# Coordinates in four partition bands, one block-diagonal distance product behind the second weighing, and another order of the tail

**Profile.** One profiled execution on the slowest core, in us unless ns is written; L12 is line 12 of the kernel. 1 busy time (PEld: TensorE's weight loads), 2 busy tenths in 40 slices (PEclk: granted clock), 3 DMA queues, 4 the chain that ended last, 5 costly groups with the idle time before them and its releaser, 6 DMA issues. The chain is left out here.

```text
span 622.7 us, 14938 instructions
## 1 busy us (share of the span) xinstructions
PE 566.6 (91%) x4922; PEld 505.7 (81%) x4922; DVE 459.2 (74%) x968; ACT 478.1 (77%) x1550; POOL 469.1 (75%) x338
## 2 busy tenths in 40 slices
PE   3564899999999999999999999999999999999995
PEld 2453888889898888888898888888898888888884
DVE  3683588787887878787887878787887878776444
ACT  2374696969787896969797897969697887959541
POOL 6948186978979696978979696978879696963150
PEclk9869699999999999999999999999999999999998
DMA  6919181826446281926345281917355371900000
GB/s 202 228 59 192 61 179 35 204 63 172 91 132 121 93 177 34 207 63 173 81 143 111 102 168 34 213 58 179 75 151 102 113 140 35 220 20 12 8 20 17
DMA packets 51532, 69.85 MB, mean 112 GB/s; under 512 B 4537, under 2 KB 38992, under 8 KB 47280
## 3 DMA queue, kind: packets, MB, share of 16 engines
q1 hardware_dynamic: 51504, 69.50, 46.1%
HBM read 48.32 MB, written 20.97 MB: 111 GB/s over the span
## 5 line engine op out<-in xcount | busy, mean ns | idle before, releaser
L539 ACT ACTIVATE prob<-prob,minus_max 128x128 f32<-128x128 f32 x512 | 198.2, 397 | 10.9 <-DVE minus_max L779 10.9
L418 POOL TENSOR_TENSOR prob<-prob,neg 128x1024 f32<-128x1024 f32 x64 | 157.9, 2467 | 5.0
L414 POOL TENSOR_TENSOR prob<-adj_t,we 128x1024 f32<-128x1024 f32 x64 | 124.0, 1938 | 14.1 <-PE ps_t L1096 9.4
L539 ACT ACTIVATION_READ_ACCUMULATOR prob<-prob,minus_max 128x1 f32 x512 | 100.2, 196 | 0.0
L779 DVE TENSOR_REDUCE minus_max<-prob 128x8 f32<-128x1024 f32 x64 | 77.7, 1215 | 1.2
L1096 PE MATMUL ps_t<-ident,prob 128*128 128x128 f32 x512 | 69.0, 278 | 2.0 <-ACT probT L550 2.0
L550 ACT ACTIVATE probT<-ps_t 128x512 f32<-128x512 f32 x128 | 69.0, 595 | 0.0
L737 DVE TENSOR_TENSOR prob<-ps_s,prob 128x1024 f32<-128x1024 f32 x48 | 57.8, 1203 | 14.1 <-PE ps_s L1007 14.0
L1096 PEld LDWEIGHTS ps_t<-ident,prob 128*128 128x128 f32 x512 | 57.6, 142 | 8.9 <-issue 3.4
L477 POOL TENSOR_TENSOR late<-ghn,late 128x512 f32<-128x512 f32 x15 | 24.3, 1619 | 39.2 <-issue 36.6
L1108 PE MATMUL ps_s<-probT,v_pad 128*32 128x128 f32 x1024 | 39.2, 278 | 14.9 <-ACT probT L550 14.9
(11 more groups left out here) (217 smaller groups left out, 1731.3 us busy)
## 6 DMA issues: line engine op xcount, KB each, us to landing
Q<-qk_dram SPq DMA_DIRECT2D x64, 256.0 KB, 4.4
qk_dram<-q_split SPq DMA_DIRECT2D x16, 512.0 KB, 2.8
qk_dram<-k_split SPq DMA_DIRECT2D x16, 512.0 KB, 3.5
K<-qk_dram SPq DMA_DIRECT2D x32, 256.0 KB, 7.5
K<-qk_dram SPq DMA_DIRECT2D x64, 128.0 KB, 8.0
xt<-in_x_dram SPq DMA_DIRECT2D x16, 256.0 KB, 4.1
adj_t<-in_adj_dram SPq DMA_DIRECT2D x16, 256.0 KB, 2.7
xr<-in_x_dram SPq DMA_DIRECT2D x16, 256.0 KB, 2.8
```

Source lines behind the costliest of these rows:

```text
L414: gp.tensor_tensor(prob[:, b], adj_t[:, parity, b].unsqueeze(1).broadcast_to([P, H, P]), we[:, :].unsqueeze(2).broadcast_to([P, H, P]), AL ...
L418: gp.tensor_tensor(prob[:, b], prob[:, b], neg[:, b].unsqueeze(1).broadcast_to([P, H, P]), ALU.add).then_inc(edge_made, 1)
L539: last = nc.scalar.activation(prob[:, b, h], prob[:, b, h], ACT.Exp, bias=minus_max[:, b, h:h + 1], accum_out=sums[:, b, h:h + 1])
```

**Starting point.**

| what | value |
|---|---|
| median of 3 runs | 626.69 us (625.87 to 628.23) |
| the profiled execution's own time | 624.51 us |
| its span in the profile | 622.7 us |
| busy: TensorE, ScalarE, GpSimd, VectorE | 566.6, 478.1, 469.1, 459.2 us |
| share of the span, same order | 91%, 77%, 75%, 74% |
| TensorE busy in 272 to 342 us | 68.38 of 70.00 us, granted clock 1.00 |
| VectorE, ScalarE, GpSimd busy there | 56.20, 58.69, 58.95 us |
| ScalarE exponentials L539 | x512, 397 ns mean of one; waited 10.9 us in all for row maxima |
| VectorE row maxima L779 | x64, 1215 ns mean of one |
| ScalarE `c_hi` L646 | x16, idle 52.0 us before it, for VectorE L881 |

**Task.**

```python
h = jnp.maximum(_layernorm(x, axis=-1), 0.0)
# layer 2, on h (called x here):
...                                     # x_conv: 1x1 conv, 17-tap conv, batch norms
s = x @ w_se.T + b_se                   # three coordinates a node
sq = jnp.sum(s * s, axis=-1)
dist = sq[:, :, None] + sq[:, None, :] - 2.0 * jnp.einsum('bnd,bmd->bnm', s, s)
A = jnp.exp(-dist) * mask               # mask is adj
msg = jax.nn.relu(x @ w_msg.T + b_msg)
x_nmp = jnp.einsum('bnm,bmd->bnd', A, msg)
x_in = jnp.concatenate([x_conv, x_nmp], axis=-1)
...                                     # a GRU cell on x_in with state x
```

**Patch.** The coordinate weights are loaded eight times over into 24 rows. Four plain fp32 products per group, each into its own band of 32 partitions, replace the full product of split parts. ScalarE writes two 128x128 forms of the coordinates, VectorE makes `U` and the block-diagonal `V` from them in nine operations, and one 512-column product makes all distances. No DMA copies rows any more. TensorE has the distance product behind `weigh(1)` and `flip(2)`, the `ghn` product ahead of the output transposes, and the message-passing product (`ps_nmp`) behind `weigh(3)`. VectorE multiplies `AT` later, takes `row_max(p, 0)` ahead of `aT`, and writes `y` behind the second layer's moments. ScalarE and GpSimd are reordered as shown.

```diff
-W_V, W_O, W_MSG = range(3)
-(W_C1, W_IR0, W_IR1, W_IZ0, W_IZ1, W_IN0, W_IN1, W_S, W_HR, W_HZ, W_HN, W_TAP) = range(12)
+W_V, W_O, W_MSG, W_S = range(4)
+(W_C1, W_IR0, W_IR1, W_IZ0, W_IZ1, W_IN0, W_IN1, W_HR, W_HZ, W_HN, W_TAP) = range(11)
...
-        ps_adjT, ps_s3, ps_v = bank[4], bank[4], bank[5]
+        ps_adjT, ps_v = bank[4], bank[5]
+        ps_coord, ps_scaled, ps_u, ps_s3 = (bank[7][:, i * P:(i + 1) * P] for i in range(4))
+        ps_v_side = ps_scaled
...
 # SyncE, each step
-                    groups(sp, u_made, t - 1)
-                    sp.dma_start(V[0:3, :, :], U[0:3, :, :]).then_inc(v_rows, 16)
-                    sp.dma_start(V[64:67, :, :], U[32:35, :, :]).then_inc(v_rows, 16)
...
 # GpSimd: rstd1 of t+2 moves from behind edge(t+1, 2) to behind rstd2 of t
-                        if b == (1 if isinstance(t, int) and t == -1 else 2) and has(t + 2):
+                        if b == 1 and isinstance(t, int) and t == -1:
                             rstd(mv1, ve1, rstd1, moments1, var1_made, rstd1_made, t + 2)
...
                 if has(t):
                     rstd(mv2, ve2, rstd2, moments2, var2_made, rstd2_made, t)
+                if has(t + 2) and not (isinstance(t, int) and t == -1):
+                    rstd(mv1, ve1, rstd1, moments1, var1_made, rstd1_made, t + 2)
...
 # ScalarE
-                if has(l):
-                    groups(act, s_full, l)
-                    ...
-                    for row, f in ((0, ACT.Identity), (32, ACT.Square)):
-                        last = nc.scalar.activation(U[row:row + 3, :, :].rearrange("p b n -> p (b n)"),
-                                                    ps_s3[row:row + 3, :], f, bias=se_bias[row:row + 3, :])
-                    last.then_inc(u_made, 1)
...
                     nc.scalar.activation(odd[:, :, :], ps_odd, ACT.Copy).then_inc(odd_made, 1)
+                    groups(act, coord_split, l - 1)
+                    nc.scalar.activation(coord[:, :], ps_s3, ACT.Identity, bias=se_bias[:, :])
+                    groups(act, odd_made, l)
+                    nc.scalar.activation(ps_scaled, ps_s3, ACT.Identity, bias=pick[:, 6:7], scale=pick[:, 4:5]
+                                         ).then_inc(coord_made, 1)
                 copy_probT(0)
...
                 exp(t, 2)
+                copy_probT(1)
+                exp(t, 3)
+                copy_probT(2)
                 if has(l):
                     groups(act, dist_full, l)
                     groups(act, AT_made, l - 1)
                     nc.scalar.activation(near[:, :], ps_dist, ACT.Exp, scale=2.0).then_inc(near_made, 1)
-                copy_probT(1)
-                exp(t, 3)
-                copy_probT(2)
+                copy_probT(3)
...
 # ScalarE then: rden_wide, ghn, aT, n_hi, exp(p, 0), c_hi
 #   (before: n_hi, rden_wide, copy_probT(3), aT, ghn, c_hi, exp(p, 0))
...
 # VectorE
                     add_edge(t, 3)
                     row_max(t, 3)
+                    if has(l):
+                        groups(dve, coord_made, l)
+                        V_.tensor_tensor(ps_coord, coord[:, :], ps_scaled, ALU.mult)
+                        V_.tensor_tensor(coord_hi[:, :], coord[:, :], ps_scaled, ALU.mult).then_inc(coord_split, 1)
+                        groups(dve, coord_split, l)
+                        V_.tensor_scalar(ps_u, ps_coord, kind[:, 1:2], pick[:, 2:3], ALU.mult, ALU.add)
+                        V_.tensor_scalar(ps_v_side, ps_coord, kind[:, 4:5], pick[:, 3:4], ALU.mult, ALU.add
+                                         ).then_inc(coord_picked, 1)
+                        groups(dve, coord_picked, l)
+                        groups(dve, dist_full, l - 1)
+                        V_.scalar_tensor_tensor(U[:, :], coord_hi[:, :].bitcast(F32), pick[:, 0:1], ps_u, ALU.mult, ALU.add)
+                        for b in range(G):
+                            rows = slice(BAND * b, BAND * b + BAND)
+                            last = V_.scalar_tensor_tensor(V[rows, b], coord_hi[rows, :].bitcast(F32), pick[rows, 1:2],
+                                                           ps_v_side[rows, :], ALU.mult, ALU.add)
+                        last.then_inc(uv_made, 1)
                     denominator(t, 2)
...
 # VectorE then: even_sums, out_t, even_columns with denominator(t, 3), AT, moments_1,
 #   add_edge(p, 0), row_max(p, 0), aT, n_lo, x2, moments of x2, y, c_lo, xn2, xn1
 #   (before: AT, out_t, even sums and columns, n_lo, moments_1,
 #   add_edge(p, 0), aT, y, row_max(p, 0), x2, moments of x2, c_lo, xn2, xn1)
...
 # TensorE
-                    groups(pe, adjT_made, l)
-                    product(ps_s3, W(W_S), h2T, h2_lo_made, l).then_inc(s_full, 1)
...
                 scores(t, 3, q)
+                if has(l):
+                    for b in range(G):
+                        last = mm(ps_s3[BAND * b:BAND * b + BAND, :], w_full[:, W_S, 0:BAND],
+                                  h2[:, 1 - q, b * P:(b + 1) * P], start=True, stop=True)
+                    last.then_inc(s_full, 1)
                 flip(0)
...
                 even_taps(0, 5)
-                    for b in range(G):
-                        last = mm(ps_dist[:, b * P:(b + 1) * P], U[:, b], V[:, b], start=True, stop=True)
-                    last.then_inc(dist_full, 1)
                 flip(1)
                 even_taps(5, EVEN_TAPS)
+                    three(ps_ghn, W_HN, h2T, True, True).then_inc(ghn_full, 1)
...
                 weigh(1)
                 flip(2)
                 if has(l):
-                    groups(pe, AT_made, l)
-                    groups(pe, msg_made, l)
-                    for b in range(G):
-                        last = mm(ps_nmp[:, b * P:(b + 1) * P], msg[:, b], AT[:, b], start=True, stop=True)
-                    last.then_inc(nmp_full, 1)
-                pair_taps(0, 3)
-                    three(ps_ghn, W_HN, h2T, True, True).then_inc(ghn_full, 1)
+                    groups(pe, uv_made, l)
+                    mm(ps_dist, U[:, :], V[:, :, :].rearrange("p b n -> p (b n)"), start=True, stop=True
+                       ).then_inc(dist_full, 1)
+                pair_taps(0, 6)
                 flip(3)
+                    scores(p, 0, 1 - q)
+                weigh(2)
+                weigh(3)
...
                     last.then_inc(spread_full, 1)
-                pair_taps(3, 6)
-                    scores(p, 0, 1 - q)
-                weigh(2)
-                weigh(3)
+                if has(l):
+                    groups(pe, AT_made, l)
+                    groups(pe, msg_made, l)
+                    for b in range(G):
+                        last = mm(ps_nmp[:, b * P:(b + 1) * P], msg[:, b], AT[:, b], start=True, stop=True)
+                    last.then_inc(nmp_full, 1)
                 pair_taps(6, EVEN_TAPS)
```

More of the change, by code:

```diff
@@ L49 @@
 EVEN_TAPS, ODD_TAPS = TAPS // 2 + 1, TAPS // 2
-W_V, W_O, W_MSG = range(3)
-(W_C1, W_IR0, W_IR1, W_IZ0, W_IZ1, W_IN0, W_IN1, W_S, W_HR, W_HZ, W_HN, W_TAP) = range(12)
+W_V, W_O, W_MSG, W_S = range(4)
+(W_C1, W_IR0, W_IR1, W_IZ0, W_IZ1, W_IN0, W_IN1, W_HR, W_HZ, W_HN, W_TAP) = range(11)
+COORDS = 3
+COPIES = 8
+BAND = P // G
 W_PAIR = W_TAP + TAPS
@@ L82, in build @@
         w_lo = sb("w_lo", [P, BLOCKS, P], F32R)
-        w_full = sb("w_full", [P, 3, P])
+        w_full = sb("w_full", [P, 4, P])
         qk_hi = sb("qk_hi", [P, 2, HD, H], F32R)
@@ L144, in build @@
         odd_res = sb("odd_res", [P, G, HALF])
-        U = sb("U", [P, G, P])
-        V = sb("V", [P, G, P])
+        band = sb("band", [P, BAND])
+        copy = sb("copy", [P, COPIES])
+        kind = sb("kind", [P, 6])
+        pick = sb("pick", [P, 7])
+        coord = sb("coord", [P, P])
+        coord_hi = sb("coord_hi", [P, P], F32R)
+        U = sb("U", [P, P], F32R)
+        V = sb("V", [P, G, P], F32R)
         msg = sb("msg", [P, G, P])
@@ L201, in build @@
         adj_in = [sem("adj_in0"), sem("adj_in1")]
-        xr_in, v_rows, out_st = sem("xr_in"), sem("v_rows"), [sem("out_st0"), sem("out_st1")]
+        xr_in, out_st = sem("xr_in"), [sem("out_st0"), sem("out_st1")]
         const_made, ident_made, zeros_made = sem("const_made"), sem("ident_made"), sem("zeros_made")
@@ L217, in build @@
         rden_widened = sem("rden_widened")
-        (h2_made, hT_made, h1_made, u_made, msg_made, near_made, v_made, exp_made,
+        (h2_made, hT_made, h1_made, coord_made, msg_made, near_made, v_made, exp_made,
          probT_made, n_hi_made, c_hi_made, ghn_made, aT_made, r_tanh_made, z_tanh_made,
          nn_made) = (sem(n + "_made") for n in (
-             "h2", "hT", "h1", "u", "msg", "near", "v", "exp", "probT", "n_hi", "c_hi",
+             "h2", "hT", "h1", "coord", "msg", "near", "v", "exp", "probT", "n_hi", "c_hi",
              "ghn", "aT", "r_tanh", "z_tanh", "nn"))
@@ L236, in build @@
         msg_added = sem("msg_added")
+        coord_split, coord_picked, uv_made, picks = (
+            sem(n) for n in ("coord_split", "coord_picked", "uv_made", "picks"))
```

(145 more changed lines are left out.)

7 lines of the change are left out of this document (1 added, 6 removed).

**Predicted.** The prediction took VectorE to become the limit, delaying `aT` and so each next step by about 1.0 us: 626.7 + 15 (some 15 steps) - 4, about 638 us, range 616 to 655; slower by over 0.5% had chance 0.60.

**Outcome.** The edit cost 5.0% of the run time.

The changed kernel takes 658.25 us (median of 4 runs, 657.64 to 659.13), 1.050 times the kernel before (95% interval 1.0477 to 1.0524). It is 31 us slower. The profiled execution took 657.64 us, its span 655.8 us.

The account below looks back on a forecast made before the run.

Parts of the forecast that it names:

- TensorE loses about 1.0 us of work a step: Coordinate and distance products on TensorE shrink: about 1.0 us less a step, up to 16 us over 16 groups.
- That brings no gain: Most removed TensorE work lies ahead of its wait on ScalarE, whose second copy of transposed probabilities comes about 0.3 us later.
- VectorE becomes the limit through `aT`: VectorE finishes `aT` 1.2 us later; the output product needs it, so the next step starts about 1.0 us later.
- drops these two but puts in the `AT` product, 1.35 us: VectorE's 6.1 us from `y` to `aT` loses 0.73 us idle and 0.6 us `n_lo`, gains `AT` and a row maximum.
- The forecast's 7.3 us: Forecast VectorE time from the old start of `y` to the end of `aT`, in place of 6.1 us.
- The row maximum ahead of `aT`: A row maximum on VectorE's way to `aT` in the new order, priced at 1.2 us.
- Some 4 us off for the closing and the lost DMA round trip: Some 4 us off the total for shorter closing, no DMA round trip, and idle time shrinking with shorter TensorE work.
- The way to the other side: VectorE's `AT` and `y` operations run at 0.7 us, `aT` is in time, the step shortens 1.0 us: 611 us.

**Why the prediction had the direction right and the size wrong.**

The change took the kernel from 626.8 to 658.25 us, where 638 us was forecast and 655 us was the upper bound. The main cause is the new place of one VectorE operation: the product of the transposed adjacency with the exponentials of the distances (AT). It now starts 0.13 us behind a long GpSimd operation, lasts 2.84 us in place of 1.35, and delays `aT`, the scaled attention output, for which TensorE then waits about 1.6 us in each of 12 steady steps. With the exponentials moved from SBUF to PSUM and nothing else altered, the product took 0.68 us at the same place and the kernel 634.29 us: 24 of the 31 us.

- **TensorE loses about 1.0 us of work a step.** This held within what rows show: the four band products take 0.35 us from start to next start where the full product took about 0.7, and the distances 0.3 us where they took 0.9.
- **That brings no gain, as ScalarE paces the step up to the second weighing, and its copy comes about 0.3 us later.** There was no gain, but the copy did not come later: from the transposes of the normalised input to the second weighing it is 18.4 us before and after, and to the last reciprocal of the softmax 21.45 and 21.48 us. The two coordinate passes take 0.59 us on ScalarE, the `near` pass that left took 0.48. The forecast did not name the two passes writing `U`, 1.36 us, which left as well. They gave nothing back: ScalarE now waits 0.54 us for VectorE's row maximum ahead of the second exponentials, so the pace there is not ScalarE's alone.
- **VectorE becomes the limit through `aT`, which is 1.2 us later, and the output product waits for it.** The mechanism was right, the size was not. The step that failed is the sum "drops these two but puts in the `AT` product, 1.35 us": the 1.35 us were the row of the old place, where the product began with 0.79 us of a GpSimd operation left. At the new place 2.29 us of one were left, and it took 2.77 us from start to next start, 1.4 us more than the sum had. The forecast's 7.3 us with 1.4 added come to 8.7; the first half of `y` took back 0.3 (1.42 us in place of 1.74), and 8.35 us were measured. From the last reciprocal to the end of `aT` it is now 8.47 us in place of 6.20, so 2.3 us later, not 1.2. The output product comes 2.0 us later (8.53 us in place of 6.52), not 1.0.
- **The row maximum ahead of `aT` costs 1.2 us of it.** It did lie on the way: with the old end of the step put back (the row maximum behind `aT`, the second half of `y` ahead of the second residual sum, `c_hi` ahead of the exponentials), the kernel took 646.64 us, 11.6 less. No run moved the row maximum alone. The old end only gains while the product is stretched: with both altered, 637.93 us were measured, no better than with the PSUM operand alone.
- **Some 4 us off for the closing and the lost DMA round trip.** They did not come. From the last output product to the end it is 39.5 us before and 39.6 after. The opening, on which the forecast had no term, is 4.6 us longer in the profiled executions (54.59 to 59.22 us until the first output product). With the old coordinates in the new order it was 55.85 us, so most of it seems to come with the new coordinates (one profiled execution each); which of their loads and first operations costs it stays open.
- **The way to the other side: the AT product at 0.7 us, and a gain to 611 us.** The run with the PSUM operand made the first part true and gave 634.29 us. A late `aT` was not all that the change costs. That run's profiled span is 10.8 us above that of the kernel before, 6.3 us of it ahead of the first output product and 4.4 between the first and the last, as its steady step is 35.20 us against 34.87. In such a step the last reciprocal and the output product are 6.81 us apart in place of 6.52. Behind the second weighing TensorE has about 0.4 us less to do (the `ghn` product of 0.70 us has gone ahead of it, the distance product of 0.31 us has come in), but waits 0.74 us for ScalarE's last copy of probabilities, which now stands behind the exponentials of the distances. That this wait makes up the longer step is worked out from the traces; no run put the copy back.

That the added VectorE work is the main cause was ruled out by giving the kernel before the new order and leaving its coordinates as they were: 654.75 us, with the product at 2.84 us again and the same 557 us from the first to the last output product. The nine coordinate operations take 3.0 us, in place of the 1.9 us in which VectorE waited for exponentials and of the AT product that stood behind them. With the stretch gone, the new and the old coordinates gave 634.3 and 634.8 us: the new ones save about 0.3 us in each steady step (35.20 against 35.46), and in the profiled executions they lose 4.6 us in the opening.

The Trainium skill, on the page "SBUF — State Buffer", section "Who interferes with whom", says that a VectorE instruction with two SBUF inputs contends with a GpSimd instruction that reads SBUF, and that one with at most one SBUF input, outside the two-port modes, does not. The same page of the Trainium skill, section "SBUF: two separate sides", says that whichever of the two starts first has the shared ports for its whole length while the other is fully blocked. The traces of the AT product agree on each point: 2.84 us with two SBUF inputs, ending 0.55 us behind GpSimd's operation; 0.68 us with one; 0.69 us with two where GpSimd is idle. No run moved GpSimd's operations themselves.

**What to carry to other kernels.**

The duration of a VectorE operation with both inputs in SBUF depends on where it starts as well as on its size. Before it is moved, read from the timeline which GpSimd operation it will start behind, and price it as what is left of that one plus its own time. For the AT product this estimate gives 0.79 + 0.69 = 1.48 us at the old place (1.35 measured) and 2.29 + 0.69 = 2.98 us at the new one (2.84 measured). If such an operation must stand on the way to a waiting engine, try one operand in PSUM, which gave back 24 us here. And work taken from the busiest engine (91% here) can be worth nothing where the chain of other engines, here exponentials, row maxima and copies, sets when that engine may go on. Lastly, what lies ahead of the steady steps needs a term of its own: the opening made up 4.6 of the 33.1 us between the two profiled spans.

**What the runs showed of the hardware.**

A blocked VectorE operation counts as busy in the profile. VectorE was 538.0 us busy in the changed kernel and 510.9 us with the PSUM operand, for the same count of instructions. The AT product alone was 41.0 us busy in the one and 10.8 us in the other: its waiting is hidden in its durations and in no idle column. Single-input operations in SBUF are not safe either: the third of three equal `tensor_scalar` operations on 512 columns took 1.50 us in the changed kernel where it overlapped a GpSimd product, and the first two 0.43 us each (VectorE, then GpSimd):

```profile
331.66 0.43 DVE L962 TENSOR_SCALAR late<-late 128x512 f32<-128x512 f32 x1
332.06 0.43 DVE L970 TENSOR_SCALAR late<-late 128x512 f32<-128x512 f32 x1
332.40 1.50 DVE L971 TENSOR_SCALAR late<-late 128x512 f32<-128x512 f32 x1
```

```profile
332.22 1.40 POOL L483 TENSOR_TENSOR late<-ghn,late 128x512 f32<-128x512 f32 x1 [1.63 <-issue]
```

The recorded starts don't always tell which of the two is held up. In the kernel before, the same third operation started 0.12 us behind GpSimd's product and took 0.42 us, as it did in all 16 executions, while GpSimd's product took 1.67 us against 1.26 us at its shortest:

```profile
313.38 0.42 DVE L917 TENSOR_SCALAR late<-late 128x512 f32<-128x512 f32 x1
313.72 0.42 DVE L918 TENSOR_SCALAR late<-late 128x512 f32<-128x512 f32 x1
```

```profile
313.60 1.67 POOL L477 TENSOR_TENSOR late<-ghn,late 128x512 f32<-128x512 f32 x1 [2.65 <-issue]
```
